# Attention layer, first edge pass: TensorE by pairs of edge tiles, VectorE with the older pair's tops first

**Profile.** The page is one execution under the profiler, slowest core; times in us unless marked ns, Lnnn a source line. Parts: engine busy times, 40 slices in busy tenths (PEclk is TensorE's granted clock), DMA queues, the critical chain, the costliest instruction groups (busy, mean ns, idle before and its releaser), DMA issues. The chain is left out here.

```text
span 5102.7 us, 53016 instructions
## 1 busy us (share of the span) xinstructions
PE 3607.8 (71%) x15494; PEld 2477.8 (49%) x15494; DVE 2773.3 (54%) x5366; ACT 928.1 (18%) x1250; POOL 1127.4 (22%) x1098
## 2 busy tenths in 40 slices
PE   1426667723389999999974998588905688863883
PEld 1215556512267777777751334245903432343772
DVE  4046666585866656565634774743765327523552
ACT  1011110034222222222220002111202100012341
POOL 4744346500067100000002440000000017302101
PEclk8756766766699999999987999789956799966996
DMA  2034432400022222322226880110010117315663
GB/s 72 3 96 115 111 94 83 143 0 0 13 72 76 86 78 84 98 80 86 76 69 205 272 270 28 49 41 20 31 38 0 52 58 198 101 41 151 223 213 131
DMA packets 207745, 467.04 MB, mean 92 GB/s; under 512 B 51341, under 2 KB 59853, under 8 KB 207415
## 3 DMA queue, kind: packets, MB, share of 16 engines
q0 software_dynamic: 96528, 223.90, 15.5%
q1 hardware_dynamic: 111012, 240.46, 14.2%
HBM read 376.31 MB, written 87.75 MB: 91 GB/s over the span
## 5 line engine op out<-in xcount | busy, mean ns | idle before, releaser
L2162 PE MATMUL l_ps<-l_w_low,l_left_high 128*125 128x512 f32 x1600 | 663.9, 415 | 0.0
L2162 PE MATMUL l_ps<-l_w_high,l_left_high 128*125 128x512 f32 x1600 | 648.8, 405 | 9.4 <-DVE l_left_low L2183 9.4
L2162 PE MATMUL l_ps<-l_w_high,l_left_low 128*125 128x512 f32 x1600 | 653.3, 408 | 0.0
L2183 DVE TENSOR_TENSOR l_left_low<-l_XT,l_left_high 128x1000 fp32r<-128x1000 f32 x200 | 240.2, 1201 | 484.5 <-ACT l_left_high L2101 482.6
L2243 PE MATMUL l_sum_ps<-l_g,l_onehot 128*125 128x512 f32 x672 | 320.0, 615 | 107.0 <-DVE l_onehot L2236 99.9
L2162 PEld LDWEIGHTS l_ps<-l_w_low,l_left_high 128*125 128x125 f32 x1600 | 298.7, 187 | 85.5 <-issue 1.3
L2162 PEld LDWEIGHTS l_ps<-l_w_high,l_left_high 128*125 128x125 f32 x1600 | 298.9, 187 | 81.6 <-DVE l_left_low L2183 9.9
L2162 PEld LDWEIGHTS l_ps<-l_w_high,l_left_low 128*125 128x125 f32 x1600 | 299.1, 187 | 70.5 <-issue 0.2
L2119 ACT ACTIVATE l_out<-l_ps 125x512 f32<-125x512 f32 x200 | 119.7, 598 | 907.2 <-PE l_ps L2162 895.6
L2243 PEld LDWEIGHTS l_sum_ps<-l_g,l_onehot 128*125 128x125 f32 x672 | 113.6, 188 | 313.0 <-DVE l_U L2249 114.0
L2249 DVE TENSOR_TENSOR l_U<-l_U,l_sum_ps 125x1024 f32 x168 | 205.2, 1221 | 80.4 <-PE l_sum_ps L2243 80.1
(11 more groups left out here) (671 smaller groups left out, 7247.4 us busy)
## 6 DMA issues: line engine op xcount, KB each, us to landing
Y<-l_out SPq DMA_DIRECT2D x200, 250.0 KB
f_w<-in_L_ffn_w_dram SPq DMA_DIRECT2D x24, 2048.0 KB, 8.4
l_w<-in_L_gnn_weight_dram SPq DMA_DIRECT2D x16, 2048.0 KB, 10.1
f_results<-f_y SPq DMA_DIRECT2D x24, 500.0 KB
X<-in_x_dram SPq DMA_DIRECT2D x2, 5000.0 KB
pair_count<-pairs_counts POOLq DMA_DIRECT2D x5, 1220.7 KB, 16.6
l_counts<-pair_count SPq DMA_DIRECT2D x10, 610.4 KB
f_b<-in_L_ffn_b_dram SPq DMA_DIRECT2D x12, 500.0 KB
```

The lines of the kernel that those rows point to most:

```text
L2162: last = pe.matmul(ps[u][:, :], a, b, start=m == 0, stop=m == len(todo) - 1)
L2183: dve.tensor_tensor(left_low[:, u, :, :], XT[:, :, (i * 2 + u) * R:(i * 2 + u + 1) * R], left_high[:, u, :, :].bitcast(F32), ALU.subtract) ...
```

**Timings so far.**

| | before |
|---|---|
| time, median of 3 runs (lowest to highest) | 5118.85 us (5109.82 to 5126.95) |
| profiled execution: its own time, its span | 5104.51 us, 5102.7 us |
| granted TensorE clock, mean over the span | 0.833 |
| busy over the span: PE, DVE, ACT, POOL | 71%, 54%, 18%, 22% |
| first and last start of the sums' matmuls (`z`) | 350.3 us, 740.3 us |
| first and last start of `take_top` | 376.6 us, 755.4 us |
| 550 to 600 us: PE, DVE, POOL busy | 35.64, 32.41, 19.75 of 50 us |
| 550 to 600 us: granted clock, DMA share | 0.70, 0.46 |

**Reference program.**

```python
xl = (x @ Wl).reshape(n, H, D)           # H = 4 heads, D = 64
xr = (x @ Wr).reshape(n, H, D)
msg = xl[src] + xr[dst]                  # src, dst: edges and a loop per node
act = jnp.where(msg > 0, msg, NEG_SLOPE * msg)
e = jnp.einsum('ehd,hd->eh', act, att)
m = jax.ops.segment_max(e, dst, num_segments=n)
p = jnp.exp(e - m[dst])
denom = jax.ops.segment_sum(p, dst, num_segments=n)
alpha = p / (denom[dst] + 1e-16)
out = jax.ops.segment_sum(alpha[..., None] * xl[src], dst, num_segments=n)
```

**Change tried.** TensorE's loop goes over pairs of tiles: both sums of a pair, then both tops of the pair 8 pairs older (before: sum, top, sum, top, the tops 14 tiles older). The turned scores come at the corresponding place, and ScalarE's loop follows. VectorE's loop has `take_top` ahead of `weigh` in each round, for the pair 9 pairs older (before: behind `weigh`, 8 pairs older).

```diff
-    LAG = 14
+    LAG = 8
...
-                        for i in range(NT + LAG):
-                            if i % 4 == 0 and i // 4 + 1 < QUADS:
-                                turn_hot(i // 4 + 1)
-                            if i < NT:
-                                z(i)
-                            j = i - LAG
-                            if (j + 2) % 8 == 0 and (j + 2) // 8 < OCTETS and j + 2 >= 0:
-                                turn_s((j + 2) // 8)
-                            if j >= 0:
-                                top(j)
+                        for m in range(PAIRS + LAG):
+                            if m % 2 == 0 and m // 2 + 1 < QUADS:
+                                turn_hot(m // 2 + 1)
+                            if m < PAIRS:
+                                z(2 * m)
+                                z(2 * m + 1)
+                            p = m - LAG
+                            if p % 4 == 3 and (p + 1) // 4 < OCTETS and p >= -1:
+                                turn_s((p + 1) // 4)
+                            if p >= 0:
+                                top(2 * p)
+                                top(2 * p + 1)
...
-                        for m in range(NT // 2 + 8):
+                        for m in range(PAIRS + LAG + 1):
                             if m % 2 == 0 and m // 2 + 3 < QUADS:
                                 mark(m // 2 + 3)
-                            if m < NT // 2:
+                            if m > LAG:
+                                take_top(m - LAG - 1)
+                            if m < PAIRS:
                                 weigh(m)
                                 if m % 4 == 3:
                                     split_scores(m // 4)
-                            if m >= 8:
-                                take_top(m - 8)
```

More of the change, by code:

```diff
@@ L1010, in attention_layer @@
     W = 2 * (HID + H)
-    QUADS, OCTETS = NT // 4, NT // 8
-    LAG = 14
+    PAIRS, QUADS, OCTETS = NT // 2, NT // 4, NT // 8
+    LAG = 8
     with ExitStack() as st:
@@ L1241, in _ @@
                         take_hot(0)
[L1242 to L1247, removed]
+                        for m in range(PAIRS + LAG):
+                            if m % 2 == 0 and m // 2 + 1 < QUADS:
+                                take_hot(m // 2 + 1)
+                            p = m - LAG
+                            if p % 4 == 3 and (p + 1) // 4 < OCTETS and p >= -1:
+                                take_s((p + 1) // 4)
                     @block.vector
```

**Estimate beforehand.** The prediction took a TensorE-VectorE ring in the first edge pass as the bound, then the longer stream: 76 x (4.85 - 3.75) = 84 us, less about 4 given back, so 5119 - 80 = 5039 us, 8 in 10 between 5015 and 5074.

**After the run.** Run time went down by 2.4%.

| | before | changed |
|---|---|---|
| time, median of 4 runs each (lowest to highest) | 5120.66 us (5109.82 to 5126.95) | 4998.94 us (4995.98 to 5000.23) |
| ratio to before, 95% interval | 1 | 0.9764 (0.9746 to 0.9781) |
| profiled execution: its own time, its span | 5104.51, 5102.7 us | 4995.98, 4993.9 us |
| first `take_top` to last `weigh`: from, to, length | 376.6, 740.7, 364.1 us | 376.8, 622.4, 245.6 us |
| granted TensorE clock in that stretch | 0.70 | 0.90 |

The change is 121.7 us in the medians and 108.8 us between the spans of the two profiled executions; that of before was 16 us quicker than its median. In those two the pass itself ends 118.9 us sooner, the second pass gives back 6.7 us (985.7 - 755.4 = 230.3 us against 873.5 - 636.5 = 237.0), the rest 3.4 us.

What follows compares the result with a forecast made beforehand.

Steps and rivals of the forecast that it cites:

- The ring: First edge pass: TensorE and VectorE wait for each other, 99.7 and 95.5 of 320 us; new order lets both work.
- The pace that is left: First edge pass after the change: estimated 3.75 us a pair instead of 4.85, over 76 full pairs, 84 us less.
- the longer of two streams: First edge pass after the change: the slower of VectorE's and TensorE's work without the mutual waits sets the time per pair.
- VectorE without its wait: VectorE's stream in the first edge pass: (320 - 95.5) / 66 = 3.40 us a pair.
- TensorE at its lower clock: TensorE's sums and tops in the first edge pass: 3.62 us a pair, plus about 0.2 us for turned one-hots.
- What the change gives back: End of first edge pass: one more round, and GpSimd's 20 next-stage gathers nearly as long as remaining tops; about 4 us.
- The way to slower: First edge pass: gathers too late for faster sums hold up both engines; 5.1 us a pair, 5138 us; chance of slower 0.03.

**Why the direction was right and the size was not.**

The prediction was 5039 us (5015 to 5074), 80 us faster. Measured were 4998.9 us: 122 us faster, outside the range on the fast side.

**The ring: right, and the main cause.** The prediction held that TensorE and VectorE wait for each other in a ring and that the new order opens it. Before, VectorE's reduction of the tops (`take_top`), TensorE's next top and the pair's second sum, and VectorE's `weigh` (the scores from the sums) of that pair followed one another, 4.88 us a pair. Between the first `take_top` and the last `weigh` VectorE waited 111.8 us for sums, of 364.1 us; in the changed kernel it waits for none there, and the stretch is 118.5 us shorter. This is the main cause of the 122 us. That the waits were one ring, and not two engines each too slow, is shown by cutting it on either side: with TensorE's and ScalarE's part alone the kernel took 5005.4 us, with VectorE's order alone 5005.2 us, against 5112.8 us for the kernel before on that chip. In the first a pair's second sum stands behind tops whose buffer VectorE has freed two rounds before the `weigh` that needs the sum; in the second the buffer comes free before a `weigh` instead of after it. Each is enough, and the change has both.

**The pace that is left: wrong, and the step that failed.** The prediction took the longer of two streams: VectorE without its wait, 3.40 us a pair, and TensorE at its lower clock, 3.62 + 0.2 = 3.82 us, and settled on 3.75, for which it gave no reason. So TensorE was to set the pace. Measured were 3.30 us a pair (the last `weigh` of the stretch starts 244.5 us and 74 rounds after the first), and VectorE set it. The missing 0.45 us a pair, times 74, are 33 us of the 40 by which the prediction missed the measured time. The rest can't be placed: between the two profiled executions the kernels differ by 108.8 us, 29 more than forecast, and by 121.7 in the medians.

- 0.35 us of it (3.75 - 3.40) is TensorE's clock. The prediction priced TensorE at the lower level throughout; before, the granted clock of the stretch was 0.70, a mixture of both levels. In the changed kernel it was 0.90, and TensorE was busy 185.4 us of 245.6, 2.5 us a pair. Windows of 5 us of the changed kernel (columns: window, length, busy time and instructions of PE, PEld, DVE, ACT, POOL, granted clock, DMA share, GB/s):

```profile
505.00:510.00 5.00, 2.45 (x27) 2.09 (x26) 4.45 (x11) 0.00 (x0) 2.91 (x4) 1.00 0.72 176
...
520.00:525.00 5.00, 2.84 (x17) 2.45 (x18) 4.83 (x8) 0.41 (x1) 3.37 (x4) 0.67 0.71 175
525.00:530.00 5.00, 5.00 (x34) 4.44 (x34) 4.67 (x9) 1.55 (x4) 2.63 (x3) 0.65 0.51 126
530.00:535.00 5.00, 3.44 (x35) 3.07 (x33) 4.45 (x11) 1.69 (x3) 3.17 (x4) 1.00 0.73 174
```

  In the window from 520 us TensorE has waited (2.84 us busy of 5), and the clock falls to the lower of its two levels, 1.2 GHz (granted 0.50 from 522 to 528 us). Then it works without a gap, 5.00 of 5 us, and in the next window the clock is the full 2.4 GHz, and TensorE waits again. VectorE is busy 4.45 to 4.83 us in all of them: the sums and tops that TensorE has made ahead bridge the slow stretch. Not every wait costs the clock: from 505 us TensorE was busy 2.45 us of 5 and kept the full one. That the low clock before came with the ring's gaps, and not with the work itself, is shown by filling them: with the old order and TensorE's waits filled with matmuls whose result is overwritten, the granted clock rose from 0.70 to 0.93. In the Trainium skill, "TensorE: Matmul & The Clock Gate", Part 1, the default is the throttled state and "activity releases the throttle". The trace agrees, with 0.70 for the unfilled and 0.93 for the filled waits, and by that rule the 0.70 should have been read as a consequence of the waits.
- With TensorE loaded by a further four matmuls a pair the changed kernel's stretch kept its length (245.5 us against 245.6): TensorE was not the limit. With VectorE's reduction cut to half of the slots the stretch fell from 245.6 to 207.2 us: VectorE was.
- The last 0.10 us is the VectorE bound itself (3.40 - 3.30), worked out from a trace in which VectorE waits. A `weigh` that waits for nothing begins 0.08 us before the recorded end of the `take_top` ahead of it (500.41 + 1.22 = 501.63, `weigh` at 501.55), and one that waits loses this. VectorE's busy time fell from 233.8 to 227.0 us for the same work, 0.09 us a pair: 0.08 of overlap and 0.01 because a `weigh` itself took 680 ns instead of 692.

  With VectorE's 3.40 us as the pace the prediction's own sum would have come to 5119 - (76 x 1.45 - 4) = 5013 us.

**The clock as a cause of its own: real, but the smaller one.** With the old order and TensorE's wait filled with matmuls whose result is overwritten the granted clock went from 0.70 to 0.93; the stretch shrank by 28.4 us in the trace, the kernel became 17 us shorter in the medians (ratio 0.9967). VectorE still waited 83.3 us. With the clock that high, cutting the ring still brings 335.7 - 245.6 = 90 us. What the cut would bring with the clock held low was not tried.

**What the change gives back: right in kind, 6.7 us for an estimated 4.** The prediction put 4 us on one more round of VectorE's loop and on GpSimd's 20 gathers for the next pass, which would become nearly as long as VectorE's last tops. The round cost nothing that shows: from the last `weigh` to the last `take_top` it was 14.7 us before and 14.1 us after. The gathers did cost time: VectorE ended at 637.7 us and its first instruction of the second pass came only at 644.2. The changed kernel, GpSimd's last gather and VectorE's first instruction of the second pass (start, duration, instruction, idle before):

```profile
635.87 0.95 POOL L1066 DMA_INDIRECT l0b_g<-xl,by_dst  x1 [0.30 <-issue]
...
644.24 0.16 DVE L1406 MEMSET l0b_zeros<- 128x125 bf16 x1 [6.55 <-PEq L1150]
```

Before, that idle time was 0.38 us. The row names TensorE's queue, but TensorE's last matmul had ended at 636.4 us. GpSimd's last issue ended at 636.8 us, 7.4 us before this instruction, and the same distance, 7.4 or 7.5 us, is found in all six traces in which GpSimd ends that late, also where half the reduction made VectorE end earlier and it waited 10.9 us. In the other two, the kernel before and the one with the old order and filled waits, GpSimd had ended 13.4 and 9.5 us before VectorE, which went on after 0.4 us. That GpSimd's end sets this start is thus well supported; why it takes 7.4 us stays open.

**The way to slower** (gathers too late for the faster sums, 5.1 us a pair) did not come about: TensorE waited 13.3 us for gathers in the whole pass (18.4 in a second trace of the same kernel), against 8.9 before, and in the stretch VectorE waited for no sum. With the shorter reduction GpSimd's own wait for scores was down to 18.2 us from 400 us on, so the gathers are probably the next limit; no run tested it.

**What to carry to other kernels.**

Where two engines wait for each other by similar sums, write down the ring and compute each engine's stream without its waits; cutting the ring at one place, with the buffers that are there, was enough here, and the longer stream was then the pace. Price TensorE's stream at both clock levels and ask which the new pattern will have: the low granted clock beside waits was here a consequence of the waits, and it rose where TensorE had fallen behind and worked without gaps. A low mean clock is thus no price for a schedule without the waits. Look also at what follows the stage: an engine that was off the path (here GpSimd, prefetching) can become the one that opens the next stage.

**What the runs showed of the hardware.**

- In the kernel before, filling TensorE's wait with four matmuls of 256 columns a pair, whose result is overwritten, raised the granted clock of the pass from 0.70 to 0.93, although its busy share by time hardly changed (224.98 of 335.70 us, before 251.58 of 364.1).
- In VectorE's records a `weigh` that waits for nothing begins 0.08 us before the recorded end of the `take_top` ahead of it; one that has to wait loses that too.
- The second pass's first VectorE instruction came 7.4 to 7.5 us after the end of GpSimd's last issue of an indirect gather, in the six traces in which GpSimd ended at most 1.3 us before VectorE, or after it.
